# Spiking mixture of experts: two experts at a time in the two halves of the array, gated between the layers

### What is the reference?

```python
B, S, D, H, M, E, K = (4, 256, 128, 256, 64, 8, 2)
spikes_enc = sigmoid(inputs_embeds @ enc_W + enc_b)          # 1024 x 256
cont = spikes_enc.reshape(b * s, H) @ s2c_W + s2c_b          # 1024 x 64
logits = tanh(cont @ rW1 + rb1) @ rW2 + rb2                  # 1024 x 8
probs = softmax(logits)
topw, topi = top_k(probs, K)
w = topw / topw.sum(-1, keepdims=True)
gates = (one_hot(topi, E) * w[..., None]).sum(1)             # 1024 x 8, two of eight not zero
h = relu(einsum('nm,emh->enh', cont, We1) + be1[:, None, :]) # eight experts, 128 wide
expert_out = einsum('enh,ehm->enm', h, We2) + be2[:, None, :]
output_flat = einsum('enm,ne->nm', expert_out, gates)        # 1024 x 64
spikes_moe = sigmoid(output_flat @ c2s_W + c2s_b)            # 1024 x 256
decoded = sigmoid(spikes_moe @ dec_W + dec_b)                # 1024 x 128
x = x + layernorm(decoded) * ln_g + ln_b
```

### What was edited?

Weights that feed 64 rows (`s2c`, both router weights, `e1_w`, `c2s_w`) are loaded twice, once for each half of the partitions, so `contT` stands in both halves. The 64-row products of two experts (or of two token halves in the router) are issued as a pair that names different row halves of the array; the second expert layer is issued as pairs of 64-column halves, with `e2_w` as weights and `hT` moving in 512 columns, all four pairs of a token half adding up in one bank (`ACC`). The two experts' sums stay in the two partition halves and are added by the next product, whose weights stand twice. Nothing has to be turned back.

The gates are applied to the hidden activations instead. They are split into three bf16 parts, turned in one product each (L1865 of the changed kernel), and spread over 128 partitions by a bf16 product with a 24-row selector (`gate`), after which VectorE multiplies `hT` by the PSUM bank in place. The second bias enters by three bf16 products per half. Five pairs of the first layer are issued ahead, the rest inside a loop of eight steps. ScalarE makes all relus. The decoder's bias is added by VectorE. The last normalisation multiplies by `ln_g` and adds to `x` in two passes of one instruction per tile; `ln_b` is added to `x` at the stage's start, and the padding of the next stage moves there too. The loads grow from 18 to 27 in number.

```diff
-        for i in range(16):
-            e, f = i // 2, i % 2
...
-            pe.matmul(PS[:, 1 + i % 4, :], self.e1_w[:, e, :], self.contT[:, f * BANK:f * BANK + BANK], start=True, stop=True).then_inc(self.product, 1)
...
-            for e in range(NE):
-                mm = pe.matmul(bank[:, e * M:e * M + M], self.hT[:, e, t * P:t * P + P], self.e2_w[:, e, :], start=True, stop=True)
...
+    STEPS, AHEAD = 8, 5
+    ACC, GATE = (7, 0), (5, 6)
+    HID = ((1, 2), (3, 4))
+    C2S, DEC = ((1, 2), (4, 1)), ((3, 3), (2, 5))
...
+        def hidden(i):
+            f, p = i // 4, i % 4
+            if i >= 2:
+                pe.wait_ge(self.by_a, self.a["relu", i - 2, 1])
+            for j in range(2):
+                mm = pe.matmul(PS[:, self.HID[i % 2][j], :], self.e1_w[rows(j), p, :], self.contT[rows(j), half(f)], start=True, stop=True)
+            mm.then_inc(self.product, 1)
+
+        def gate(i):
+            f, p = i // 4, i % 4
+            for j in range(2):
+                if i:
+                    pe.wait_ge(self.by_v, self.gated(i - 1, j))
+                pe.matmul(PS[:, self.GATE[j], :], self.sel[:, 2 * p + j, :], self.gT[:, half(f)], start=True, stop=True).then_inc(self.product, 1)
+
+        def second(i):
+            f, p = i // 4, i % 4
+            for j in range(2):
+                pe.wait_ge(self.by_v, self.gated(i, j))
+                mm = pe.matmul(PS[rows(j), self.ACC[f], :], self.e2_w[:, 2 * p + j, :], self.hT[:, 2 * p + j, half(f)],
+                               start=(j == 1 and p == 0), stop=(p == 3))
+            mm.then_inc(self.product, 1)
...
+        def to_spikes(f):
+            pe.wait_ge(self.by_a, self.a["of", f])
+            for c in range(2):
+                pe.matmul(PS[:, self.C2S[f][c], :], self.c2s_w[:, c * P:c * P + P], self.ofT[:, half(f)], start=True, stop=True).then_inc(self.product, 1)
+
+        def decode(f):
+            pe.wait_ge(self.by_a, self.a["sp", f, 1])
+            for t in range(4):
+                for c in range(2):
+                    mm = pe.matmul(PS[:, self.DEC[f][t // 2], t * P:t * P + P], self.spT[:, c, (4 * f + t) * P:(4 * f + t + 1) * P],
+                                   self.dec_w[:, c, :], start=(c == 0), stop=(c == 1))
...
+        pe.wait_ge(self.by_v, 3)
+        for i in range(self.AHEAD):
+            hidden(i)
+        pe.wait_ge(self.by_v, self.V_PARTS)
+        for t in range(TILES):
+            mm = pe.matmul(PS[0:3 * NE, self.GATE[t // 4], (t % 4) * P:(t % 4) * P + P],
+                           self.parts[:, t, :, :].rearrange("p i e -> p (i e)"), k.identb[:, :], start=True, stop=True)
...
+            for i in range(3):
+                pe.matmul(PS[0:M, self.ACC[f], :], self.e2_parts[:, i, :], self.gT[:, half(f)], start=(i == 0), stop=False)
+        for i in range(self.STEPS):
+            gate(i)
+            if i + self.AHEAD < self.STEPS:
+                hidden(i + self.AHEAD)
+            if i:
+                second(i - 1)
+            if i == 5:
+                to_spikes(0)
+            if i == 6:
+                decode(0)
+        second(7)
+        to_spikes(1)
+        decode(1)
...
+        act.copy(self.sel[:, :, :], k.cst[0:3 * self.NE, C_SEL:C_SEL + self.NE].unsqueeze(2).to_broadcast((3 * self.NE, self.NE, P))).then_inc(self.sel_set, 1)
...
+        for i in range(self.AHEAD):
+            relu(i)
+        act.wait_ge(self.product, self.p["gates_turned"])
+        act.copy(self.gT[:, half(0)], PS[0:3 * self.NE, self.GATE[0], :]).then_inc(self.by_a, 1)
+        for i in range(self.AHEAD, self.STEPS):
+            relu(i)
+        act.wait_ge(self.product, self.p["e2", 3])
+        act.copy(self.ofT[:, half(0)], PS[:, self.ACC[0], :]).then_inc(self.by_a, 1)
+        spikes(0)
...
+        v.tensor_tensor(self.k.x[:, :, :], self.k.x[:, :, :], self.ln_b[:, :].unsqueeze(1).to_broadcast((P, TILES, D)), ALU.add).then_inc(self.shifted, 1)
...
+        done(v.tensor_copy(self.parts[:, :, 0, :], gates))
+        own()
+        done(v.tensor_tensor(gates, gates, self.parts[:, :, 0, :], ALU.subtract))
...
+        for i in range(self.STEPS):
+            if i == 7:
+                v.wait_ge(self.product, self.p["dec", 0, 1])
+                done(v.tensor_tensor(self.k.y[:, 0:4, :], PS[:, self.DEC[0][0], :].rearrange("p (t d) -> p t d", t=4),
+                                     self.dec_b[:, :].unsqueeze(1).to_broadcast((P, 4, D)), ALU.add))
+            f, pair = i // 4, i % 4
+            for j in range(2):
+                h = self.hT[:, 2 * pair + j, f * BANK:f * BANK + BANK]
+                v.wait_ge(self.by_a, self.a["relu", i, j])
+                v.wait_ge(self.product, self.p["gate", i, j])
+                done(v.tensor_tensor(h, h, PS[:, self.GATE[j], :], ALU.mult))
...
+        for t in range(TILES):
+            v.wait_ge(ln.s_mv, TILES * n + t + 1)
+            v.scalar_tensor_tensor(k.y[:, t, :], k.y[:, t, :], ln.mv[:, t, 0:1], self.ln_g[:, :], ALU.subtract, ALU.mult).then_inc(ln.s_y, 1)
...
+            v.scalar_tensor_tensor(k.x[:, t, :], k.y[:, t, :], ln.rstd[:, t:t + 1], k.x[:, t, :], ALU.mult, ALU.add)
```

More of the change, by code:

```diff
@@ new lines, in __init__ @@
+        self.shifted = s("moe_x_shifted")
+        halves = [(f, c) for f in range(2) for c in range(2)]
+        order = [("enc",) + fc for fc in halves] + [("cont", f) for f in range(2)] + ["r1", "r2"]
+        order += [("e1", i) for i in range(self.AHEAD)] + ["gates_turned"]
+        for i in range(self.STEPS):
+            order += [("gate", i, 0), ("gate", i, 1)]
+            order += [("e1", i + self.AHEAD)] if i + self.AHEAD < self.STEPS else []
+            order += [("e2", i - 1)] if i else []
+            order += [("c2s", 0, 0), ("c2s", 0, 1)] if i == 5 else [("dec", 0, 0), ("dec", 0, 1)] if i == 6 else []
@@ new lines, in __init__ @@
+        order += [("e2", 7), ("c2s", 1, 0), ("c2s", 1, 1), ("dec", 1, 0), ("dec", 1, 1)]
+        self.p = {name: n + 1 for n, name in enumerate(order)}
+        order = [("enc",) + fc for fc in halves] + ["tanh", "exp"] + [("relu", i, j) for i in range(self.AHEAD) for j in range(2)]
+        order += ["gates"] + [("relu", i, j) for i in range(self.AHEAD, self.STEPS) for j in range(2)]
+        order += [("of", 0), ("sp", 0, 0), ("sp", 0, 1), ("y", 0, 0), ("of", 1), ("sp", 1, 0), ("sp", 1, 1), ("y", 1, 0), ("y", 1, 1)]
@@ L1776, in load @@
         self.n_loads = 16 * len(pairs)
[L1778 to L1779 removed]
     def tensor(self, pe):
         PS, k, NE, M = self.k.PS, self.k, self.NE, self.M
+        half = lambda f: slice(f * BANK, f * BANK + BANK)
+        rows = lambda h: slice(64 * h, 64 * h + 64)
         pe.wait_ge(self.loaded, self.n_loads)
@@ L1795, in tensor @@
             pe.wait_ge(self.by_v, f + 1)
-            pe.matmul(PS[0:64, 6 + f, :], self.r1_w[:, :], self.contT[:, f * BANK:f * BANK + BANK], start=True, stop=True).then_inc(self.product, 1)
-        pe.wait_ge(self.by_a, 6)
+            mm = pe.matmul(PS[rows(f), 6, :], self.r1_w[rows(f), :], self.contT[rows(f), half(f)], start=True, stop=True)
+        mm.then_inc(self.product, 1)
+        pe.wait_ge(self.by_a, self.a["tanh"])
+        for t in range(4):
+            for f in range(2):
+                mm = pe.matmul(PS[:, self.ACC[1 - f], t * NE:t * NE + NE], self.tanhT[rows(f), t * P:t * P + P], self.r2_w[rows(f), :],
+                               start=True, stop=True)
@@ L1931, in vector @@
         own()
-        done(v.tensor_tensor(self.gates[:, 0, :, :], self.gates[:, 0, :, :], self.gates[:, 1, :, :], ALU.add))
+        gates = self.gates[:, 0, :, :]
+        done(v.tensor_tensor(gates, gates, self.gates[:, 1, :, :], ALU.add))
         own()
-        assert n == self.V_E1
-        for i in range(1, 16, 2):
-            v.wait_ge(self.product, self.P_E1 + i + 1)
-            done(v.tensor_scalar(self.hT[:, i // 2, BANK:2 * BANK], PS[:, 1 + i % 4, :], self.e1_b[:, i // 2:i // 2 + 1], 0.0, ALU.add, ALU.max))
@@ new lines, in vector @@
+        own()
+        done(v.tensor_tensor(gates, gates, self.parts[:, :, 0, :], ALU.subtract))
+        own()
+        done(v.tensor_copy(self.parts[:, :, 1, :], gates))
+        own()
+        done(v.tensor_tensor(gates, gates, self.parts[:, :, 1, :], ALU.subtract))
+        own()
+        done(v.tensor_copy(self.parts[:, :, 2, :], gates))
+        assert n == self.V_PARTS, n
+        v.wait_ge(self.product, self.p["gates_turned"])
+        done(v.tensor_copy(self.gT[:, BANK:2 * BANK], PS[0:3 * NE, self.GATE[1], :]))
@@ L2433, in constants @@
     c[0:2, C_ONE:C_ONE + P] = 1.0
+    for i in range(3):
+        c[8 * i:8 * i + 8, C_SEL:C_SEL + 8] = np.eye(8)
     return c
```

257 lines of the change are left out of this document (123 added, 134 removed).

### Where does the old version spend its time?

How to read it: one execution, slowest core, us unless ns; L and a number is a source line. 1 busy time by engine, 2 the same in 40 slices (tenths; PEclk the granted TensorE clock), 3 DMA queues, 4 the chain that set the end, 5 groups by cost and what they waited for, 6 DMA issues and landing times. The chain is left out here.

```text
span 1215.1 us, 17084 instructions
## 1 busy us (share of the span) xinstructions
PE 962.8 (79%) x6107; PEld 606.0 (50%) x6110; DVE 697.9 (57%) x2632; ACT 466.6 (38%) x1099; POOL 6.1 (0%) x26
## 2 busy tenths in 40 slices
PE   4999996699999999968888735560118999599888
PEld 3666664356666656554455332230006486266536
DVE  3655655466566665654555189999992332545243
ACT  3555554555555555632244341121222201223350
POOL 0000000000000000000000000000001000000000
PEclk9999998699999999985689567885558555668678
DMA  8610000000000000000000000000000000000000
GB/s 239 123 30 2 1 1 1 0 1 1 1 1 1 1 1 1 1 1 1 1 2 1 1 2 1 1 0 1 1 0 1 0 1 1 1 1 1 1 1 18
DMA packets 24597, 13.44 MB, mean 11 GB/s; under 512 B 12282, under 2 KB 22851, under 8 KB 24516
## 3 DMA queue, kind: packets, MB, share of 16 engines
q1 hardware_dynamic: 24516, 12.36, 4.2%
HBM read 11.84 MB, written 0.52 MB: 10 GB/s over the span
## 5 line engine op out<-in xcount | busy, mean ns | idle before, releaser
L436 ACT ACTIVATE wide_probs<-PS,wide_nmax 128x512 f32<-128x512 f32 (+2 forms) x256 | 140.1, 555 | 48.9 <-DVE wide_nmax L361 48.9
L361 DVE TENSOR_REDUCE wide_nmax<-PS 128x2 f32<-128x1024 f32 (+2 forms) x128 | 113.6, 888 | 35.5 <-PE PS L306 26.0
L306 PE MATMUL PS<-wide_kT,wide_qT 64*128 64x512 f32 (+2 forms) x512 | 112.0, 515 | 2.0 <-ACT wide_kT L430 2.0
L319 PE MATMUL PS<-constants,wide_probs 128*128 128x128 f32 x704 | 101.4, 278 | 0.0
L284 PE MATMUL PS<-wide_pT,wide_v 128*64 128x256 f32 (+1 forms) x768 | 90.2, 370 | 0.2 <-DVE wide_v L356 0.2
L319 PEld LDWEIGHTS PS<-constants,wide_probs 128*128 128x128 f32 x704 | 78.1, 141 | 18.8 <-ACT wide_probs L436 11.9
L442 ACT COPY wide_pT<-PS 128x512 f32<-128x512 f32 (+2 forms) x128 | 57.7, 451 | 45.6 <-PE PS L319 45.6
L367 DVE COPY wide_pT<-PS 128x512 f32<-128x512 f32 (+2 forms) x128 | 66.1, 517 | 2.7
L1495 PE MATMUL PS<-w_up_or_diagonal,constants 128*128 128x512 f32 (+2 forms) x44 | 28.9, 746 | 47.4 <-DVE w_up_or_diagonal L1634 47.4
L284 PEld LDWEIGHTS PS<-wide_pT,wide_v 128*64 128x64 f32 x768 | 49.7, 136 | 29.3 <-issue 10.6
L1525 PE MATMUL PS<-w_signs,ident_bf 128*128 128x512 bf16 (+2 forms) x10 | 5.6, 561 | 73.5 <-ACT w_signs L1584 73.5
(11 more groups left out here) (406 smaller groups left out, 1852.4 us busy)
## 6 DMA issues: line engine op xcount, KB each, us to landing
ctx_by_lane<-ctx_dram SPq DMA_DIRECT2D x4, 256.0 KB, 7.8
top_w<-L_ffn_W_dram SPq DMA_DIRECT2D x2, 512.0 KB
constants<-constants_dram SPq DMA_DIRECT2D x1, 675.0 KB, 5.7
x<-x_dram SPq DMA_DIRECT2D x1, 512.0 KB, 4.5
l0x_wq<-L_xattn_Wq_dram SPq DMA_DIRECT2D x1, 512.0 KB, 8.9
l0x_wk<-L_xattn_Wk_dram SPq DMA_DIRECT2D x1, 512.0 KB, 5.2
l0x_wv<-L_xattn_Wv_dram SPq DMA_DIRECT2D x1, 512.0 KB, 7.2
l0x_bv<-L_xattn_bv_dram SPq DMA_DIRECT2D x1, 512.0 KB, 5.3
```

The lines of the kernel that those rows point to most:

```text
L306: mm = pe.matmul(PS[:, self.S[qt][h], 0:self.keys(qt)], w.qT[rows, n % 2, qt * P:qt * P + P], w.kT[rows, n % 2, 0:self.keys(qt)], start=Tr ...
L319: mm = pe.transpose(PS[:, self.T[h], kt * P:kt * P + P], w.probs[:, qt, h, kt * P:kt * P + P], ident)
L361: v.tensor_reduce(w.nmax[:, (2 * n + qt) % 4, :], PS[:, self.S[qt][0]:self.S[qt][1] + 1, 0:self.keys(qt)], AX.X, ALU.max, negate=True).the ...
L436: act.activation(w.probs[:, qt, h, 0:self.keys(qt)], PS[:, self.S[qt][h], 0:self.keys(qt)], ACT.Exp, bias=w.nmax[:, (2 * n + qt) % 4, h:h ...
```

### How fast was the old version?

| | us |
|---|---|
| median of 3 runs | 1221.2 (1219.28 to 1222.57) |
| the profiled execution, own time | 1216.67 |
| its span, first to last instruction | 1215.1 |
| busy: TensorE / weight loads / VectorE / ScalarE | 962.8 / 606.0 / 697.9 / 466.6 |
| mean granted clock of TensorE | 0.809 |
| DMA engines busy, by 40 slices of 30 us | 0.8, 0.6, 0.1 in the first three, then 0.0 |

### Did it help?

Change in run time: -4.0%.

The changed kernel takes 1167.92 us in the median of 4 runs (1165.47 to 1171.81), the kernel before 1220.24 in 4 runs beside it (1205.83 to 1222.57); the ratio is 0.960 with an interval of 0.954 to 0.966. The prediction was 1174.

The account below looks back on a forecast made before the run. TensorE was held to set the pace until the normalisation, slowed by a low clock and a half-used array. Stage terms summed to 64.7 us against 111.8; 1216.67 less 47.1 gave 1169.6, plus 4.5 made 1174, range 1164 to 1193.

Parts of the forecast that it names:

- encoder and router: Start of the stage: 15.0 us against 15.06, router products in alternate halves, added copies and additions hidden in idle time.
- first layer to turned gates: Five pairs issued ahead, then the gate copy: 10.2 us, with ten ScalarE relus of 0.71 setting the pace.
- bias: Six second-bias products and a hand-off before the loop: 2.5 us, between 1.75 and 3.35.
- gated loop: Gates to last second-layer product: 24.2 us, TensorE setting the pace, first 8.7 us at the low clock.
- tail after the last pair: Copy, spike products, sigmoid, decode and addition after the last second-layer pair: 7.0 us at the high clock, 11.2 low.
- normalisation: Last layer normalisation: 5.8 us instead of 8.92, three whole-tensor passes gone and six of eight statistics done early.
- stage: First transpose to the next stage's first product: 64.7 us against 111.8, a gain of 47.1.
- Outside the stage: Rest of the program: no move in the sum; the range allowed 4 us for the stage that follows.
- (c): Second expert layer: only column halves fail to overlap, since both write one bank; 5.3 us more, 1179, chance 0.07.
- (d): Array empties at every change of tile, so halves run one after the other; slower, 1228, chance 0.03.
- (b): Clock stays low to the stage's end: stage 84.9 us, gain 26.9, 1194, chance 0.22.
- (a): High clock throughout the loop: stage 58.7 us, gain 53.1, 1168, chance 0.18.

Follow-up runs that it names:

- Merged: Fill gap, plus VectorE copying the first half's turned gates and four of eight last-normalisation statistics taken ahead of the second half's additions: 1158.55 us, ratio 0.955.
- row pairs alone: Kernel before the change, with only its first expert layer issued as pairs of experts in the two row halves: 1197.04 us, ratio 0.988.
- rows serial: Changed kernel with both products of each first-layer pair in the same row half, so they can't overlap: 1197.10 us, ratio 0.988 of the kernel before.
- columns serial: Changed kernel with both products of each second-layer pair in the same 64 columns, so they can't overlap: 1172.00 us, ratio 0.966 of the kernel before.
- fill gap: Changed kernel with the sixth first-layer pair moved from the loop into TensorE's wait for the gate copies, ahead of the bias: 1164.68 us, ratio 0.958.
- Full rows: Kernel before the change, with first-layer products padded by zero weights to 128 rows and none overlapping: 1197.17 us, ratio 0.986.

### Why was the prediction right?

The mechanism came out as forecast: both kinds of halves overlap, TensorE sets the pace, and the clock rises inside the loop. That 1174 stands within 7 us of 1167.92 is in part luck. The stage came out 4.3 us shorter than its sum, the program outside it 6.3 longer, and the median, put 4.5 above the profiled execution, lies 3.9 below it.

| term | predicted | measured |
|---|---|---|
| encoder and router | 15.0 | 14.36 |
| first layer to turned gates | 10.2 | 8.89 |
| bias | 2.5 | 1.41 |
| gated loop | 24.2 | 23.25 |
| tail after the last pair | 7.0 | 6.40 |
| normalisation | 5.8 | 6.13 |
| stage | 64.7 | 60.44 |

*Encoder and router*: the router's products were said to save between nothing and half of some 2 us; they saved 1.0 (1.06 us in the changed kernel), and the selector copy stayed hidden before the first sigmoid, as said.

*First layer*: ScalarE set it, as forecast. Only the size was off: 0.71 us a relu was taken from a busy time of 0.69 and a gap, but back to back they follow one another faster than the busy time of one. The timeline of ScalarE shows eight in 4.92 us, 0.615 each:

```profile
951.90 4.92 ACT L1918 ACTIVATE moe_hT<-PS,moe_e_b 128x512 f32<-128x512 f32 x8 [0.44 <-PE PS L1828]
956.71 0.56 ACT L1928 CAST moe_gatesT<-PS 24x512 bf16<-24x512 f32 x1
```

The prediction weighed against the change what the Trainium skill says in "TensorEngine Tiling (Array Packing)", section PSUM Bottleneck: tiling speeds up the products and not the emptying of PSUM. The trace agrees for this piece, with 8.89 us where the products alone were estimated at 7.5, and not for the loop, where VectorE and ScalarE wait for TensorE.

*Bias*: priced between the clock's two levels; it ran at 2.4 GHz (1.00 in its window), since the fall came only at 959.

*Loop*: TensorE set it, no wait was added, and its beginning ran at the low level, as forecast. That stretch lasted 6.9 us (959.0 to 965.9) and not 8.7. With 6.9 in the prediction's own formula, 6.9 + (1 - 6.9/37.3) x 20.2, the loop comes to 23.4; it took 23.25. Two gate products of 0.27 and a pair of 0.94 make 1.48, and a step took 1.54. The Trainium skill, "TensorEngine Tiling (Array Packing)", section Key Properties, has a change of tiling mode drain TensorE; by these prices no more than 0.06 us a step is left for that at the high level.

*Tail*: the eight decoder pieces, priced at 2.45 from the 9.8 of the earlier trace rows, took 2.05; the 9.8 had been measured with one-row products between them.

*Normalisation*: the step that failed. Six of the eight statistics were to be done early; the timeline of VectorE shows all eight behind the last addition of the decoder's bias:

```profile
987.50 0.42 DVE L2028 TENSOR_TENSOR y<-PS,moe_dec_b 128x256 f32<-128x256 f32 x1 [0.47 <-PE PS L1855]
987.85 1.64 DVE L2054 BATCH_NORM_STATS2 ln_stats<-y 128x6 f32<-128x128 f32 x8
989.40 0.62 DVE L2057 BATCH_NORM_AGGREGATE ln_mv<-ln_stats 128x2 f32<-128x6 f32 x8
989.94 2.15 DVE L2060 SCALAR_TENSOR_TENSOR y<-y,ln_mv,moe_ln_g 128x128 f32<-128x128 f32 x8
```

The data of the first half were there much earlier, but the list of VectorE has the additions first. It cost 0.7 us: 1.11 of the statistics lie behind the last sigmoid instead of two eighths of 1.64. Merged, which mends it for four of them, got 0.57 back.

*Outside the stage*: the sum let nothing move there. The stage began 2.5 us later and the remainder took 3.8 more, so 51.4 became 45.1. In the eleven other profiles, whose work there is the same, this remainder took from 166.9 us (row pairs alone, mean clock 0.78) to 177.5 (rows serial, 0.71): TensorE has 904 records there in either, busy 146.3 and 155.9 us. The prediction allowed 4 us of that in its range.

*Rivals*: (c) and (d), halves that don't overlap, are refuted by the timeline's 2.01, 1.06 and 1.01 us a pair, and columns serial shows what (c) costs: 6.1 us of stage, 5.3 by the prediction. (b), low to the end, is nearly what rows serial does, and did not happen here. (a), high throughout the loop, needed one pair more in the gap: fill gap's stage of 56.3 stands near the 58.7 that (a) was given. The 97 us at 0.50 "with TensorE always busy", which the prediction held for (b), are a misreading: in the earlier trace rows it is busy for 84.6 of them, and without a gap only in the two expert layers.

What the prediction did not see is how much hangs on the clock rather than on the overlap. Full rows gave 15.5 us with no overlap at all; rows serial lost 24.8 when 12.7 at most were overlap. Not tried: full rows in both layers, so what the clock alone would give in the whole stage is open.

### What carries over to other kernels?

Where the clock column reads 0.50 while TensorE is busy without a gap, look at what it streams: in these runs 64-row f32 products one at a time, 64-column products behind a full weight load and one-row products between others ran at 1.2 GHz for 15 to 50 us, and pairs of halves, or the same products padded to 128 rows with zeros, were followed by 2.4 GHz. Before a dense loop, put useful full products into the wait for small ones. And read a change of a few us from its own stage: the rest of an unchanged program took from 166.9 to 177.5 us here, with the clock.

### What was unexpected of the hardware?

Adding zeros made a product cheaper, through the clock: 16 products of 128 rows took 16.55 us where 16 of 64 rows took 27.58. A gap of 1.27 us, with 0.62 us of small products before it and 1.4 us of 24-row ones behind it, was followed by 6.9 us at half the clock; one pair of 1.06 us in the gap avoided that. And eight reads of a 128x512 bank by ScalarE pass in 0.615 us each, though each shows 0.686 busy.
